# Two norms' weights: from the turned activations into the raw weight matrices

## The chip, the cores and the metric

One Trainium2 chip, the program on all 8 cores, one batch element on each. The metric is the device time of one execution in microseconds (us), that of the slowest core. The work is in float32; every product of two float32 matrices is made of three matmuls on rounded parts (fp32r), explained below.

## The reference, cut to what matters

Per core, x is 512 tokens by 512 channels (T, C), the context 512 by 512.

```python
x = x + tanh(g_xattn) * cross_attention(layernorm(x), ctx)         # 16 heads of 32
h = layernorm(x)
h = h + attention(rmsnorm(h, w_ln1))       # causal, 16 heads, 32 plain + 32 rotary
x = x + tanh(g_ffn) * (h + moe(rmsnorm(h, w_ln2)))

def rmsnorm(x, w):  return w * (x / sqrt(mean(x * x) + EPS))
def attention(x):   q = x @ Wq; ckv = x @ Wkva                     # 64 latents + 32 rotary
                    kv = ckv[:64] @ Wkvb; ...; return y @ Wo
def moe(x):         shared(x) + sum over top 2 of 8: p_e * (silu(x @ Wg[e]) * (x @ Wu[e])) @ Wd[e]
```

All 8 routed experts are computed for all tokens, weighted with p_e or 0. Widths are 256 inside an expert. What the change rests on is that (w * n) @ W is n @ (w[:, None] * W): the norm's weight can sit on the rows of the matrices behind it. Those are Wq and Wkva for w_ln1, and Wgate, Wg, Wu for w_ln2.

## The kernel before, in words

**Layout and parts.** P is 128 partitions, TT = 4 token tiles, KC = 4 channel tiles, G = 4 groups of four heads, I = 256, GU = 2 * KC * I = 2048 columns of gate and up weights of an expert. A matrix that TensorE multiplies is kept as a main part (rounded to fp32r by a ScalarE copy) and a rest (value minus main part, made by VectorE or POOL). `split_sum` (L43, its matmuls at L51) sums main*main, rest*main and main*rest.

**Stages.** First the cross attention ("a"), to about 140 us: its group loop alternates scores, maxima, exponentials on ScalarE (L498) and the weighing matmuls. Then the first turn: x is summed up and normalised tile by tile on VectorE and POOL (L766 to L774, L353, L356), TensorE transposes each tile into one PSUM bank, 128 channels a time (L1204), and the bank becomes the matrix `xT`. Then latents, queries, keys, values of the causal attention ("b") and its group loop, to about 282 us. Then the second turn: sum (L857), square (L603), mean (L862), power and scaling (L408, L411), transposes (L1280) and the matrix `oT`. Last the expert loop: STEPS = 9 steps, the shared expert first. A step multiplies gate, up and, for the expert before, down weights.

**Where w_ln1 and w_ln2 sit now.** Channels lie on partitions in the turned matrix, so the norm's weight is one scalar per partition and channel tile, `w1[:, k]` or `w2[:, k]`. ScalarE copies the bank in KC = 4 parts of 128x128, each scaled by its column (L544 in the first turn, L596 in the second, inside `y_mains`), and VectorE makes the rests in four parts, `scaled_rests` (L797). TensorE waits for `h_rest` and `y_rest`, counted in parts: half of them let it start on the first 256 tokens, all of them on the rest. At the second turn ScalarE's program is square of tile t (L603), then the copy of tile t - 2, and so on.

**TensorE in the gaps.** `keep_clock` (L988) runs a few matmuls ahead of each tile's transposes. Behind the last transposes of the first turn come the latents in two halves (L51, 12 matmuls each), behind those of the second turn the first 256 tokens of the shared expert's gate (24 matmuls), then the logits (L1296, 12), the other 256 tokens (24), and the up product (24).

**Raw weights.** SP loads them in a fixed order. `lat_raw` (with `kva_raw` in it) and `bq_raw[1]` share one buffer of `stage`, `wp_raw` and `bq_raw[0]` the other. ScalarE makes the main parts in the group loop of attention a: Wkva at group 1 (L531), the first half of Wq at group 2 and the second at group 3 (L536), each waiting for its load. POOL makes the rests at the end of its part of each group (L333, L340). The experts' gate and up weights come into two buffers in turn (`gu_raw`), ScalarE copies them (`gu_main_of`, L571), VectorE makes the rest (L842). A load of expert n waits until the rest of expert n - 2 is made.

**POOL's program** is one list in order: constants, weight rests, the bias, then for each group of attention a `normalise` (L325) of the group before, `output_rest` (L318) and a weight rest. At the last group ScalarE's copy L436 waits for `normalise`, its own weight copy L536 stands behind, and the exponentials behind that. Then the first turn, the rotary parts (L365 to L370), and for each group of attention b `output_rest`, and four times `trim` (two affine selects each, L382, that zero what the mask hides; TensorE waits for them before it weighs the tile, L1083), with a rest of Wo or `normalise` between. Then the second turn, and in the expert loop one rest of the hidden matrix a step (L417).

Of the kernel before, what the change touches and what calls it, by code (L numbers as in the profile page):

```python
# [14 lines left out]
P = 128  # L15
# [54 lines left out]
def build(nc, ctx, x, ctx_in, g_xattn, g_ffn, w_k, w_q, w_v, w_p, b_proj, w_ln1, w_bq, w_latent, w_wo, w_ln2,  # L70
# [81 lines left out]
    banks = ctx.enter_context(nc.psum_tensor("banks", [P, 8, 512], F32))  # L152
    bank = [banks[:, n, :] for n in range(8)]
    CTX_TURN_BANK, X_TURN_BANK, A_OUT_BANK = (4, 5, 6, 7), (4, 5, 6, 7), (4, 5, 0, 1)
    B_TURN_BANK, B_OUT_BANK, Y_BANK = (2, 3, 6, 7), (4, 5, 2, 3), (0, 1, 6, 7)
# [49 lines left out]
    gu_in, d_in = [sem(f"gu_in{n}") for n in range(2)], [sem(f"d_in{n}") for n in range(2)]  # L205
    gu_main, gu_rest, d_main, d_rest = sem("gu_main"), sem("gu_rest"), sem("d_main"), sem("d_rest")
    gate_sum, up_sum, silu_done, hidden_done = sem("gate_sum"), sem("up_sum"), sem("silu_done"), sem("hidden_done")
    hid_main, hid_rest, down_sum, added = sem("hid_main"), sem("hid_rest"), sem("down_sum"), sem("added")
# [64 lines left out]
    def _(pool):  # L273
# [33 lines left out]
        for t in range(TT):  # L307
# [3 lines left out]
        nc.gpsimd.iota(expert[:], pattern=[[1, E]], base=0, channel_multiplier=0,  # L311
                       allow_small_or_imprecise_dtypes=True).then_inc(const_ready, 1)
        pool.wait_ge(wgate_main, 1)
        nc.gpsimd.tensor_tensor(wgate[:, 1], gate_raw[:], wgate[:, 0].bitcast(F32), ALU.subtract).then_inc(wgate_rest, 1)
# [12 lines left out]
        def wp_rest_of():  # L327
            pool.wait_ge(wp_main, 1)
            nc.gpsimd.tensor_tensor(a_wp[:, 1], wp_raw, a_wp[:, 0].bitcast(F32), ALU.subtract).then_inc(wp_rest, 1)

        def lat_weight_rests():
            pool.wait_ge(kv_main, 2)
            nc.gpsimd.tensor_tensor(b_kva[:, 1], kva_raw, b_kva[:, 0].bitcast(F32), ALU.subtract).then_inc(kv_rest, 1)  # L333
            nc.gpsimd.tensor_tensor(b_kvb[:, 1], kvb_raw, b_kvb[:, 0].bitcast(F32), ALU.subtract).then_inc(kv_rest, 1)
# [8 lines left out]
        pool.wait_ge(res_ready, TT)  # L343
        for g in range(G):
            if g:
                normalise(a, g - 1)
                output_rest(a, g - 1)
            (wp_rest_of, lat_weight_rests, lambda: bq_rest_of(0), lambda: bq_rest_of(1))[g]()
# [42 lines left out]
        for g in range(G):  # L391
            if g > 1:
                output_rest(b, g - 2)
            for n in range(TT):
                trim(g, n)
                if g == 0 and n < 2:
                    rope_rest_of(G - 1 + n)
                if g == 1:
                    wo_rest_of(n)
                if g and n == (1 if g == G - 1 else 2):  # L400
                    normalise(b, g - 1)
                if g == G - 1 and n == 2:
                    output_rest(b, g - 1)
# [9 lines left out]


        for n in range(STEPS):
            pool.wait_ge(hid_main, n + 1)
            nc.gpsimd.tensor_tensor(hT[:, n % 2, 1], hidden, hT[:, n % 2, 0].bitcast(F32),  # L417
                                    ALU.subtract).then_inc(hid_rest, 1)

    @block.scalar  # L420
    def _(act):
# [62 lines left out]
        for t in range(TT - 1):  # L484
            v_copy(a, A_BANK, t)
        act.wait_ge(gate_in, 16)
        nc.scalar.activation(wgate[:, 0], gate_raw[:], ACT.Copy).then_inc(wgate_main, 1)
# [36 lines left out]
        for g in range(G):  # L524
            for k in range(TT):
                exps(a, g, k, False)
                if k == (1 if g == G - 1 else 3) and g:
                    output_main(a, g - 1)
                if k == 1 and g == 1:
                    act.wait_ge(raw_in[0], 16)  # L530
                    nc.scalar.activation(b_kva[:, 0], kva_raw, ACT.Copy).then_inc(kv_main, 1)  # L531
                    nc.scalar.activation(b_kvb[:, 0], kvb_raw, ACT.Copy).then_inc(kv_main, 1)
                if k == 1 and g >= 2:

                    act.wait_ge(raw_in[g - 1], 16)
                    nc.scalar.activation(b_wq[:, 0, 2 * g - 4:2 * g - 2],  # L536
                                         bq_raw[g - 2].rearrange("p (k c) -> p k c", k=2), ACT.Copy).then_inc(bq_main, 1)
# [3 lines left out]
        for t in range(TT):  # L541
            act.wait_ge(h_turned, t + 1)
            for k in range(KC):
                nc.scalar.activation(xT[:, 0, k, t * P:(t + 1) * P], bank[B_TURN_BANK[t]][:, k * P:(k + 1) * P],  # L544
                                     ACT.Copy, scale=w1[:, k:k + 1]).then_inc(h_main, 1)

# [19 lines left out]
        def gu_main_of(n):  # L566

            act.wait_ge(gu_in[n % 2], 16 * (n // 2 + 1))
            if n >= 2:
# [23 lines left out]
        def y_mains(t):  # L593
            act.wait_ge(y_turned, t + 1)
            for k in range(KC):
                nc.scalar.activation(oT[:, 0, k, t * P:(t + 1) * P], bank[Y_BANK[t]][:, k * P:(k + 1) * P], ACT.Copy,  # L596
                                     scale=w2[:, k:k + 1]).then_inc(y_main, 1)

# [32 lines left out]
    def _(dve):  # L631
# [159 lines left out]

        def scaled_rests(dst, banks_of, w, main, rest, t):

            dve.wait_ge(main, (t + 1) * KC)
            at = slice(t * P, (t + 1) * P)
            for k in range(KC):
                nc.vector.scalar_tensor_tensor(out=dst[:, 1, k, at], in0=bank[banks_of[t]][:, k * P:(k + 1) * P],  # L797
                                               scalar=w[:, k:k + 1], in1=dst[:, 0, k, at].bitcast(F32), op0=ALU.mult,
                                               op1=ALU.subtract).then_inc(rest, 1)

# [9 lines left out]
        for t in range(TT):  # L810
            scaled_rests(xT, B_TURN_BANK, w1, h_main, h_rest, t)

# [68 lines left out]
        for t in range(TT):  # L881
            scaled_rests(oT, Y_BANK, w2, y_main, y_rest, t)
        for t in range(TT):
# [64 lines left out]
    def _(pe):  # L948
# [289 lines left out]
        for half in range(2):  # L1238
            at = slice(half * HALF, (half + 1) * HALF)
            pe.wait_ge(h_rest, (half + 1) * TT * KC // 2)  # L1240
            last = split_sum(pe, bank[LAT_BANK][:, at], lambda a_, k: b_kva[:, a_, k, 0:P], lambda a_, k: xT[:, a_, k, at],
# [41 lines left out]
        def wide(n, up, first=0, end=T):  # L1283

            w, at = expert_w[n % 2], up * KC * I
            for j in range(IC):
                last = split_sum(pe, banks[:, IC * up + j, first:end],
                                 lambda a_, k: w[:, a_, at + k * I + j * P:at + k * I + (j + 1) * P],
                                 lambda a_, k: oT[:, a_, k, first:end], range(KC))
# [21 lines left out]
        for n in range(STEPS):  # L1311
# [3 lines left out]
            if n == 0:  # L1315

                pe.wait_ge(y_rest, TT * KC // 2)
                wide(0, 0, 0, HALF)
                pe.wait_ge(wgate_rest, 1)
                pe.wait_ge(y_rest, TT * KC)  # L1320
                logits()
# [80 lines left out]
```

## Time and profile before

| | us |
|---|---|
| median of 3 runs | 448.22 (447.62 to 494.12) |
| the profiled execution's own time | 448.47 |
| its span on the slowest core (core 0) | 446.8 |
| spans of the eight cores | 440.0 to 446.8 |
| busy: PE / DVE / ACT / POOL | 410.7 / 233.7 / 161.4 / 130.9 |

PE is TensorE, DVE VectorE, ACT ScalarE, POOL GpSimd, SPq the queue of SyncE; PEld is TensorE's loading of weights. A row "PE banks L51 x24" is 24 matmuls that line 51 issued into PSUM. In square brackets stands how long the engine was idle before the row, and for whom it waited. The granted clock is TensorE's, as a share of full speed.

### The profile page before, as it was taken

To read this page: it belongs to the slowest core of one execution; us is meant where nothing else is said; L and a number is where in the kernel's file an instruction comes from. 1 tells how busy PE (TensorE), PEld (TensorE's weight loads), DVE (VectorE), ACT (ScalarE), POOL (GpSimd) and SP (SyncE) were. 2 spreads that over 40 slices of the span, in tenths; PEclk is the share of its full clock that TensorE was granted. 3 is DMA by queue.
4 is the path that set the end of the run, shared out by engine and by line. 5 is a ranking of instruction groups with operands and counts; after the bars stand their busy time and mean duration, and the time that the engine had idled before them with its cause. 6 is when DMAs were issued, how large, how long until landed. Compare 5 with 4: busy or idle time off the path is not lost.

```text
span 446.8 us, 7133 instructions; the slowest of 8 cores (440.0 to 446.8 us)
## 1 busy us (share of the span) xinstructions
PE 410.7 (92%) x3030; PEld 283.4 (63%) x3030; DVE 233.7 (52%) x415; ACT 161.4 (36%) x226; POOL 130.9 (29%) x124
## 2 busy tenths in 40 slices
PE   2789879999989598997999998999999999999997
PEld 2567554444346376775464654678888888888885
DVE  0484345597635835653363637786536335435414
ACT  1355114566562324114233543446314314313110
POOL 1239330014462934335145225312202202202201
PEclk9999969999999999999799999999999999999999
DMA  7941020002000000005100000603430331210002
GB/s 159 328 149 61 10 96 0 1 2 95 1 2 0 0 2 0 1 1 179 59 3 1 3 1 1 235 1 131 152 141 13 129 141 41 101 48 0 1 2 94
DMA packets 5600, 26.70 MB, mean 60 GB/s; under 512 B 896, under 2 KB 896, under 8 KB 3648
## 3 DMA queue, kind: packets, MB, share of 16 engines
q1 hardware_dynamic: 5328, 25.97, 17.3%
q8 instruction: 24, 0.39, 0.4%
q0 software_dynamic: 240, 0.27, 0.2%
q14 instruction: 8, 0.07, 0.0%
HBM read 25.19 MB, written 1.05 MB: 59 GB/s over the span
## 4 chain that ended last, share of the span: by engine, by line
PE 78%; DVE 6%; POOL 6%; ACT 4%; issue 3%; DMA 2%; SPq 0%; ACTq 0%; POOLq 0%; DVEq 0%
PE banks L51 45%; PE banks L1001 10%; PE banks L1009 7%; PE banks L1083 5%; PE banks L1096 5%; PE banks L1105 3%; DMA stage<-in_ctx 2%; DVE neg_max L692 2%; POOL prob L356 1%; ACT prob L498 1%; PE banks L1013 1%; POOL arena L302 1%; POOL prob L382 1%; DVE o_norm L715 1%; PE banks L1296 1%
## 5 line engine op out<-in xcount | busy, mean ns | idle before, releaser
L51 PE MATMUL banks<-oT,arena 128*128 128x512 f32 (+1 forms) x456 | 100.1, 378 | 0.1
L692 DVE TENSOR_REDUCE neg_max<-banks 128x1 f32<-128x512 f32 (+3 forms) x128 | 69.0, 585 | 46.0 <-PE banks L1013 30.8
L51 PEld LDWEIGHTS banks<-oT,arena 128*128 128x128 f32 x456 | 82.4, 188 | 16.4 <-issue 0.3
L498 ACT ACTIVATE prob<-banks 128x1024 f32<-128x1024 f32 (+3 forms) x64 | 54.2, 862 | 75.5 <-PE banks L1001 75.3
L1009 PE MATMUL banks<-qk 32*128 32x512 f32 (+2 forms) x384 | 60.8, 402 | 0.2
L417 POOL TENSOR_TENSOR xT<-prob,xT 128x1024 fp32r<-128x1024 f32 x9 | 21.7, 2408 | 123.9 <-ACT xT L628 123.9
L1001 PE MATMUL banks<-qk 32*128 32x512 f32 (+2 forms) x384 | 51.8, 400 | 6.6 <-ACT prob L498 4.0
L1001 PEld LDWEIGHTS banks<-qk 32*128 32x128 f32 x384 | 28.3, 187 | 41.6 <-ACT prob L498 20.7
L51 PE MATMUL banks<-arena,xT 128*128 128x512 f32 x216 | 50.3, 389 | 0.0
L51 PEld LDWEIGHTS banks<-arena,xT 128*128 128x128 f32 x216 | 40.5, 188 | 8.4
L51 PE MATMUL banks<-xT,arena 128*128 128x512 f32 (+1 forms) x180 | 43.3, 394 | 2.4 <-ACT v L432 1.1
L51 PEld LDWEIGHTS banks<-xT,arena 128*128 128x128 f32 x180 | 32.8, 196 | 10.5 <-ACT v L432 1.9
L940 DVE TENSOR_TENSOR prob<-banks,prob 128x1024 f32<-128x1024 f32 x9 | 11.0, 1224 | 52.0 <-PE banks L51 52.0
L1009 PEld LDWEIGHTS banks<-qk 32*128 32x128 f32 x384 | 34.0, 187 | 5.7 <-DVE neg_max L692 3.1
L929 DVE SCALAR_TENSOR_TENSOR x_tok<-banks,sums,x_tok 128x512 f32<-128x512 f32 x32 | 24.0, 751 | 16.2 <-PE banks L51 15.2
L1083 PE MATMUL banks<-prob,v 128*32 128x512 f32 (+3 forms) x256 | 29.6, 535 | 0.4 <-POOL prob L382 0.4
L382 POOL TENSOR_SCALAR_AFFINE_SELECT prob<-prob 128x256 f32<-128x256 f32 x32 | 14.3, 451 | 52.8 <-ACT prob L498 52.7
L1096 PE MATMUL banks<-prob,ones 128*32 128x512 f32 (+3 forms) x256 | 29.0, 525 | 0.9 <-POOL prob L382 0.9
L628 ACT ACTIVATE xT<-prob 128x1024 fp32r<-128x1024 f32 x9 | 9.6, 1062 | 47.8 <-DVE prob L940 47.8
L1105 PE MATMUL banks<-arena,oT 128*128 128x512 f32 x96 | 23.6, 397 | 2.5 <-DVE oT L735 2.5
L715 DVE RECIPROCAL o_norm<-sums 128x128 f32<-128x128 f32 (+1 forms) x18 | 21.8, 1210 | 7.4 <-ACT sums L521 7.4
L1105 PEld LDWEIGHTS banks<-arena,oT 128*128 128x128 f32 x96 | 17.6, 188 | 9.5 <-DVE oT L735 3.3
(160 smaller groups left out, 534.5 us busy)
## 6 DMA issues: line engine op xcount, KB each, us to landing
stage<-in_experts SPq DMA_DIRECT2D x5, 1024.0 KB, 5.8
v<-in_experts SPq DMA_DIRECT2D x4, 1024.0 KB, 5.8
sums<-in_experts SPq DMA_DIRECT2D x5, 512.0 KB, 3.6
stage<-in_Wq SPq DMA_DIRECT2D x2, 1024.0 KB, 6.0
prob<-in_experts SPq DMA_DIRECT2D x4, 512.0 KB, 3.7
stage<-in_ctx SPq DMA_DIRECT2D x2, 512.0 KB, 6.9
prob<-in_W_k SPq DMA_DIRECT2D x2, 512.0 KB, 11.1
x_tok<-in_x SPq DMA_DIRECT2D x1, 1024.0 KB, 13.1
```

The lines of the kernel that those rows point to most:

```text
L51: last = pe.matmul(out, stationary(a, k), moving(b, k), start=(n == 0), stop=(n == 3 * len(chunks) - 1))
L382: nc.gpsimd.affine_select(out=tile, in_=tile, compare_op=ALU.is_ge, fill=0.0, base=0, pattern=[[0, 2], [1, P]], channel_multiplier=-1).the ...
L417: nc.gpsimd.tensor_tensor(hT[:, n % 2, 1], hidden, hT[:, n % 2, 0].bitcast(F32), ALU.subtract).then_inc(hid_rest, 1)
L498: nc.scalar.activation(prob[:, k % 2, 2 * p:2 * p + 2, q0:], banks[:, 2 * p:2 * p + 2, at:at + T - q0], ACT.Exp, scale=(D2 if causal else ...
L692: nc.vector.tensor_reduce(neg_max_of[:, h:h + 1, t], bank[at][:, 0:(t + 1) * P if causal else T], AX_X, ALU.max, negate=True).then_inc(s.m ...
L715: last = nc.vector.reciprocal(o_norm[:, at], sum_out[:, at])
L929: nc.vector.scalar_tensor_tensor(out=x_tok[:, t], in0=banks[:, 4 + t, :], scalar=share, in1=x_tok[:, t], op0=ALU.mult, op1=ALU.add).then_i ...
L1001: return pe.matmul(to, *terms[n], start=(n == 0), stop=(n == len(terms) - 1))
L1009: return pe.matmul(to[:, 0:width], *terms[n], start=(n == 0), stop=(n == len(terms) - 1 and not causal), skip_group_check=causal)
L1083: last = pe.matmul(bank[PV_BANK][head(h), first:], v[:, k, c:c + HD], prob[:, place % 2, h, first:], start=(place == 0), stop=(place == TT ...
L1096: last = pe.matmul(bank[SUM_BANK][head(h), first:], ones[:], prob[:, place % 2, h, first:], start=(place == 0), stop=(place == TT - 1), sk ...
L1105: product = pe.matmul(bank[out_bank[t]], oT[:, a_, g, t * P:(t + 1) * P], w[:, b_, g, :], start=(g == 0 and n == 0), stop=(g == G - 1 and ...
```

## The change

POOL multiplies w_ln1 into the raw Wkva and Wq and w_ln2 into the raw Wgate, Wg and Wu, in place, before ScalarE and VectorE split them. The copies and rests of the turned matrices take a whole bank each and no longer scale; the counts that TensorE waits for are cut to one a tile. So that one POOL instruction scales both the gate and up rows of a channel tile, the host puts their columns side by side for each k, and `wide` finds them there. The scales of the experts stand one step ahead of their use and more: expert 0's in group 2 of attention b, expert 1's behind the second turn, expert n + 2's at the start of step n.

```diff
+    tiles_of = lambda n: bank[n].rearrange("p (k c) -> p k c", k=KC)
...
+    w_scaled, gate_scaled, gu_scaled = sem("w_scaled"), sem("gate_scaled"), sem("gu_scaled")
...
+        pool.wait_ge(small_in, 6 * 16)
+        pool.wait_ge(gate_in, 16)
+        for k in range(KC):
+            last = nc.gpsimd.tensor_scalar(gate_raw[:, k], gate_raw[:, k], w2[:, k:k + 1], 1.0, ALU.mult, ALU.mult)
+        last.then_inc(gate_scaled, 1)
         pool.wait_ge(wgate_main, 1)
...
+        def scale_latent():
+            pool.wait_ge(raw_in[0], 16)
+            for k in range(KC):
+                last = nc.gpsimd.tensor_scalar(kva_raw[:, k], kva_raw[:, k], w1[:, k:k + 1], 1.0, ALU.mult, ALU.mult)
+            last.then_inc(w_scaled, 1)
+        def scale_queries(m):
+            pool.wait_ge(raw_in[m + 1], 16)
+            for k in range(2):
+                part = bq_raw[m][:, k * 2 * C:(k + 1) * 2 * C]
+                last = nc.gpsimd.tensor_scalar(part, part, w1[:, 2 * m + k:2 * m + k + 1], 1.0, ALU.mult, ALU.mult)
+            last.then_inc(w_scaled, 1)
+        def scale_gate_up(n):
+            pool.wait_ge(gu_in[n % 2], 16 * (n // 2 + 1))
+            for k in range(KC):
+                part = gu_raw[n % 2][:, k * 2 * I:(k + 1) * 2 * I]
+                last = nc.gpsimd.tensor_scalar(part, part, w2[:, k:k + 1], 1.0, ALU.mult, ALU.mult)
+            last.then_inc(gu_scaled, 1)
...
         for g in range(G):
+            if g == 1:
+                scale_latent()
+            elif g > 1:
+                scale_queries(g - 2)
             if g:
                 normalise(a, g - 1)
                 output_rest(a, g - 1)
...
             if g > 1:
                 output_rest(b, g - 2)
+            if g == 2:
+                scale_gate_up(0)
...
+        scale_gate_up(1)
         for n in range(STEPS):
+            if n < STEPS - 2:
+                scale_gate_up(n + 2)
             pool.wait_ge(hid_main, n + 1)
...
-        act.wait_ge(gate_in, 16)
+        act.wait_ge(gate_scaled, 1)
...
-                    act.wait_ge(raw_in[0], 16)
+                    act.wait_ge(w_scaled, 1)
...
-                    act.wait_ge(raw_in[g - 1], 16)
+                    act.wait_ge(w_scaled, g)
...
-            for k in range(KC):
-                nc.scalar.activation(xT[:, 0, k, t * P:(t + 1) * P], bank[B_TURN_BANK[t]][:, k * P:(k + 1) * P],
-                                     ACT.Copy, scale=w1[:, k:k + 1]).then_inc(h_main, 1)
+            nc.scalar.activation(xT[:, 0, :, t * P:(t + 1) * P], tiles_of(B_TURN_BANK[t]), ACT.Copy).then_inc(h_main, 1)
...
-            act.wait_ge(gu_in[n % 2], 16 * (n // 2 + 1))
+            act.wait_ge(gu_scaled, n + 1)
...
-        def scaled_rests(dst, banks_of, w, main, rest, t):
-            dve.wait_ge(main, (t + 1) * KC)
+        def turned_rest(dst, banks_of, main, rest, t):
+            dve.wait_ge(main, t + 1)
             at = slice(t * P, (t + 1) * P)
-            for k in range(KC):
-                nc.vector.scalar_tensor_tensor(out=dst[:, 1, k, at], in0=bank[banks_of[t]][:, k * P:(k + 1) * P],
-                                               scalar=w[:, k:k + 1], in1=dst[:, 0, k, at].bitcast(F32), op0=ALU.mult,
-                                               op1=ALU.subtract).then_inc(rest, 1)
+            nc.vector.tensor_tensor(dst[:, 1, :, at], tiles_of(banks_of[t]), dst[:, 0, :, at].bitcast(F32),
+                                    ALU.subtract).then_inc(rest, 1)
...
-            pe.wait_ge(h_rest, (half + 1) * TT * KC // 2)
+            pe.wait_ge(h_rest, (half + 1) * TT // 2)
...
-            w, at = expert_w[n % 2], up * KC * I
+            w, at = expert_w[n % 2], up * I
-                                 lambda a_, k: w[:, a_, at + k * I + j * P:at + k * I + (j + 1) * P],
+                                 lambda a_, k: w[:, a_, at + 2 * k * I + j * P:at + 2 * k * I + (j + 1) * P],
```

The second turn's copy (`y_mains`) and the waits for `y_rest` change in the same way.

## Rows read from the trace of the kernel before

**Rows 1.** The chain that ended last: by engine (page), and its last long piece.
```profile
PE 78%; DVE 6%; POOL 6%; ACT 4%; issue 3%; DMA 2%; SPq 0%; ACTq 0%; POOLq 0%; DVEq 0%
...
301.83 141.72 PE banks L51 x624
```

**Rows 2.** Timeline, first turned matrix, last tile: start us, us, engine, line.
```profile
156.29 0.66 PE L1204 MATMUL banks<-ident,prob 128*128 128x128 f32 x4 [1.12 <-POOL prob L356]
...
156.70 1.67 PE L51 MATMUL banks<-xT,arena 128*128 128x256 f32 x12
...
156.98 1.14 ACT L544 ACTIVATE xT<-banks,w 128x128 fp32r<-128x128 f32 x4 [1.57 <-PE banks L1204]
...
158.16 1.13 DVE L797 SCALAR_TENSOR_TENSOR xT<-banks,w,xT 128x128 fp32r<-128x128 f32 x4 [1.58 <-ACT xT L544]
...
159.34 3.99 PE L51 MATMUL banks<-xT,arena 128*128 128x256 f32 x22 [0.96 <-DVE xT L797]
```

**Rows 3.** Timeline, second turned matrix, last two tiles.
```profile
288.60 1.12 ACT L596 ACTIVATE oT<-banks,w 128x128 fp32r<-128x128 f32 x4
...
289.60 0.64 ACT L603 ACTIVATE prob<-stage 128x512 f32<-128x512 f32 x1
...
289.61 0.69 POOL L411 TENSOR_SCALAR prob<-stage,ssq 128x512 f32<-128x512 f32 x1
...
290.36 0.15 DVE L862 TENSOR_SCALAR ssq<-ssq 128x1 f32<-128x1 f32 x1 [1.49 <-ACT prob L603]
...
290.60 0.55 POOL L408 TENSOR_TENSOR ssq<-ssq,mhalf 128x1 f32<-128x1 f32 x1 [0.30 <-DVE ssq L862]
...
291.99 0.66 PE L1280 MATMUL banks<-ident,prob 128*128 128x128 f32 x4 [0.51 <-POOL prob L411]
...
292.73 3.10 PE L51 MATMUL banks<-oT,arena 128*128 128x256 f32 x24
```

**Rows 4.** Groups by form: line, engine, shapes, count | busy us, mean ns | idle before.
```profile
L458 ACT ACTIVATE ctxT<-banks 128x512 fp32r<-128x512 f32 x4 | 2.1, 603 | 8.6 <-PE banks L957 8.6
...
L640 DVE TENSOR_TENSOR ctxT<-banks,ctxT 128x512 fp32r<-128x512 f32 x4 | 2.5, 684 | 8.3 <-ACT ctxT L458 8.3
...
L304 POOL TENSOR_SCALAR sums<-sums,tgx 128x512 f32<-128x512 f32 x1 | 0.7, 706 | 0.0
...
L411 POOL TENSOR_SCALAR prob<-stage,ssq 128x512 f32<-128x512 f32 x4 | 2.8, 690 | 0.4
...
L356 POOL TENSOR_SCALAR prob<-x_tok,mv,stat 128x512 f32<-128x512 f32 x4 | 8.3, 2076 | 0.4
```

**Rows 5.** Timeline of POOL, ScalarE and VectorE, first attention, last two groups.
```profile
110.11 1.90 ACT L536 ACTIVATE arena<-stage 128x2048 fp32r<-128x2048 f32 x1
...
115.52 1.28 POOL L325 TENSOR_TENSOR o_norm<-sums,o_norm 128x512 f32<-128x512 f32 x1 [9.49 <-DVE o_norm L715]
...
120.56 4.74 POOL L340 TENSOR_TENSOR arena<-stage,arena 128x1024 fp32r<-128x1024 f32 x2
...
124.44 3.35 DVE L715 RECIPROCAL o_norm<-sums 128x512 f32<-128x512 f32 x1 [3.69 <-ACT sums L521]
...
127.93 1.28 POOL L325 TENSOR_TENSOR o_norm<-sums,o_norm 128x512 f32<-128x512 f32 x1 [2.63 <-DVE o_norm L715]
```

**Rows 6.** One VectorE line: ns min/median/max of its instructions, first and last start.
```profile
L837 DVE TENSOR_SCALAR stage<-x_tok,mv,stat x4: 448/623/1501, 270.2 to 271.6; 128x512 f32<-128x512 f32 x4
```

**Rows 7.** Timeline, second attention, start of its third group.
```profile
243.09 0.41 POOL L382 TENSOR_SCALAR_AFFINE_SELECT prob<-prob 128x256 f32<-128x256 f32 x1 [0.67 <-ACT prob L498]
...
246.73 0.43 PE L1083 MATMUL banks<-prob,v 128*32 128x128 f32 x8
```

**Rows 8.** Expert loop: a POOL group by form, and loads from issue to landing.
```profile
L417 POOL TENSOR_TENSOR xT<-prob,xT 128x1024 fp32r<-128x1024 f32 x9 | 21.7, 2408 | 123.9 <-ACT xT L628 123.9
...
v<-in_experts SPq DMA_DIRECT2D x4, 1024.0 KB, 5.8
```

**Rows 9.** Stretch 207 to 221 us: busy us of PE, PEld, DVE, ACT, POOL; clock, DMA share, GB/s.
```profile
207.00:221.00 14.00, 12.22 (x127) 6.16 (x119) 4.26 (x7) 5.36 (x5) 2.90 (x5) 0.76 0.33 114
```

More of the change, by code:

```diff
@@ L594, in y_mains @@
             act.wait_ge(y_turned, t + 1)
-            for k in range(KC):
-                nc.scalar.activation(oT[:, 0, k, t * P:(t + 1) * P], bank[Y_BANK[t]][:, k * P:(k + 1) * P], ACT.Copy,
-                                     scale=w2[:, k:k + 1]).then_inc(y_main, 1)
+            nc.scalar.activation(oT[:, 0, :, t * P:(t + 1) * P], tiles_of(Y_BANK[t]), ACT.Copy).then_inc(y_main, 1)
         for t in range(TT + 1):
@@ L790, in _ @@
         nc.vector.tensor_scalar(stat[:, 0], mv[:, :, 1], EPS, None, ALU.add).then_inc(var_ready, 1)
-        def scaled_rests(dst, banks_of, w, main, rest, t):
-            dve.wait_ge(main, (t + 1) * KC)
+        def turned_rest(dst, banks_of, main, rest, t):
+            dve.wait_ge(main, t + 1)
             at = slice(t * P, (t + 1) * P)
-            for k in range(KC):
-                nc.vector.scalar_tensor_tensor(out=dst[:, 1, k, at], in0=bank[banks_of[t]][:, k * P:(k + 1) * P],
-                                               scalar=w[:, k:k + 1], in1=dst[:, 0, k, at].bitcast(F32), op0=ALU.mult,
-                                               op1=ALU.subtract).then_inc(rest, 1)
+            nc.vector.tensor_tensor(dst[:, 1, :, at], tiles_of(banks_of[t]), dst[:, 0, :, at].bitcast(F32),
+                                    ALU.subtract).then_inc(rest, 1)
         def rope_of(n):
@@ L810, in _ @@
         for t in range(TT):
-            scaled_rests(xT, B_TURN_BANK, w1, h_main, h_rest, t)
+            turned_rest(xT, B_TURN_BANK, h_main, h_rest, t)
         dve.wait_ge(lat_main, 1)
@@ L881, in _ @@
         for t in range(TT):
-            scaled_rests(oT, Y_BANK, w2, y_main, y_rest, t)
+            turned_rest(oT, Y_BANK, y_main, y_rest, t)
         for t in range(TT):
@@ L1315, in _ @@
             if n == 0:
-                pe.wait_ge(y_rest, TT * KC // 2)
+                pe.wait_ge(y_rest, TT // 2)
                 wide(0, 0, 0, HALF)
                 pe.wait_ge(wgate_rest, 1)
-                pe.wait_ge(y_rest, TT * KC)
+                pe.wait_ge(y_rest, TT)
                 logits()
@@ L1375 @@
     bq = rows(a_in[f + "Wq"][:, q_columns()]).reshape(P, 2, KC * C)
-    expert = lambda g, u, d: np.concatenate([flat(g), flat(u), flat(d)], axis=1)
+    beside = lambda g, u: np.concatenate([rows(g), rows(u)], axis=2).reshape(P, -1)
+    expert = lambda g, u, d: np.concatenate([beside(g, u), flat(d)], axis=1)
     experts = [expert(a_in[f + "sWg"][0], a_in[f + "sWu"][0], a_in[f + "sWd"][0])]
```

## The prediction, made before the changed kernel was run

> **What bounds the kernel now.** I read the chain that ended last first. TensorE holds 78% of it, VectorE and POOL 6% each, ScalarE 4%, and from 301.83 us on one piece of 624 matmuls runs 141.72 us without another engine in it [rows 1]. So in the expert loop only TensorE's own work counts, and this change leaves its matmuls as they are in number and shape. What can move the end are the places where TensorE waits for a turned matrix, and every wait that the new POOL work could lengthen. I therefore read the timeline at both turns, then POOL's at each place where a multiplication is put.
>
> At the first turn the last tile's four transposes end at 156.95. TensorE goes on with the first half of the latents (12 matmuls, 156.70 to 158.37), while ScalarE copies the bank in four parts (1.14 us) and VectorE makes the rest in four (1.13 us); the second half starts at 159.34, released by VectorE, 0.96 us idle [rows 2]. At the second turn the last tile has cover: 24 matmuls from 292.73 need only tiles 0 and 1 and run 3.10 us. What is late there is the chain into the transposes: square of tile 3 on ScalarE (289.60), its mean on VectorE (290.36), power and scaling on POOL (290.60 on), transposes at 291.99 [rows 3].
>
> **The change, part by part.**
>
> First turn. A PSUM tile of 128x512 that goes out in one piece costs ScalarE 603 ns and VectorE 684 ns [rows 4], against 1.14 and 1.13 us for four parts. The shape of the new ones is the same, only their output lies in four strips of 128. New times: copy 156.98 + 0.60 = 157.58, rest from 157.62 (the same 0.04 between the two as now) to 158.31, TensorE at 158.36. The first half of the latents ends at 158.37, so the two limits meet and the gain is 159.34 - 158.37 = 0.97 us. Bounds: nothing if strips cost as much as parts, and no more than 0.97 since the first half is in front. I take 0.97, since everything behind (latents, queries, keys) is released by TensorE and moves with it. Tiles 0 to 2 gain nothing: each waits for POOL's normalisation, 2.08 us each [rows 4].
>
> Second turn. The copy of tile 0 (288.60, 1.12 us in four parts) stands ahead of the square of tile 3. In one piece it ends some 0.5 us earlier and the square starts near 289.1. POOL then becomes the limit: its scaling of tile 2 runs 289.61 to 290.30, and the power of tile 3, which waited until 290.60, can start at 290.27, the usual overlap of two POOL instructions. Gain 0.33 us [rows 3]. Tile 3's own copy and rest get 1 us faster, under the 24 matmuls, so that is worth nothing. Bounds: 0 to 0.5.
>
> POOL's multiplications. Not one of the new ones is in the trace, but the same operation is: a scale from one column per partition and an immediate 1.0, 690 ns (other output) and 706 ns (in place) for 128x512. A nearby one, with two such columns, takes 2076 ns [rows 4]. I take 0.70 for 512 columns, as the operands are the same, and keep 2.08 as the upper end. With some 0.17 us of each taken as fixed, an estimate from the 0.41 us of a trim over 256 columns [rows 7], 1024 columns are 1.2 us and 256 about 0.45.
> - Gate weights: four instructions over 8 columns, under 1 us together, behind the last addition of the bias and before a wait for ScalarE that POOL sits in for several us. Zero.
> - Latent weights: 4 x 0.45 = 1.8 us at the start of the first attention's second group, where POOL is idle for tens of us. Zero.
> - Queries 0: 2 x 1.2 = 2.4 us. POOL is free from 115.52 - 9.49 = 106.03, so it ends at 108.4, ahead of ScalarE's copy at 110.11 that now waits for it and ahead of the normalisation at 115.52 [rows 5]. Zero, 1.7 us to spare.
> - Queries 1: 2.4 us from 125.30 (end of the two rests, 120.56 + 4.74) to 127.7. The normalisation at 127.93 stands right behind, and it is on the path: ScalarE's output copy and weight copy, then the exponentials wait for it. It has 0.2 us to spare [rows 5]. Zero; 0.15 us if 1024 columns cost 2 x 0.70.
> - Gate-up 0: 4 x 0.70 = 2.8 us. POOL is free at 243.09 - 0.67 = 242.42, so it ends at 245.2; the two trims behind it, 0.41 us each, end at 246.0. TensorE weighs that tile at 246.73 [rows 7]. Zero, 0.7 us to spare.
> - Gate-up 1: 2.8 us behind POOL's last scaling (291.61 in the new time), to 294.4. ScalarE's copy of these weights now waits for that, 0.7 us later than today; TensorE reaches gate-up 1 only after 24 + 12 + 24 + 24 matmuls of the first expert, past 307 us. Zero.
> - Gate-up 2 to 8: 2.8 us each while POOL is idle 123.9 us over its nine rests of 2.4 us, nearly 14 us each; the load takes 5.8 us and is issued a step before [rows 8]. The copy that waits for it comes a step later. Zero.
>
> The moved columns of the gate-up weights change only addresses, and the loads keep their sizes.
>
> VectorE and POOL together. Both slow each other in this trace: four equal VectorE scalings (L837) took 448 to 1501 ns while POOL had trims and a normalisation beside them [rows 6]. The place where that would hurt is Queries 1, since VectorE's reciprocal runs over the same stretch, 124.44 to 127.79. But the last 0.86 us of POOL's two rests lay under that reciprocal, and the pair took 4.74 us, 2.37 each [rows 5], close to the 2.41 us of the same shape in the loop [rows 8]; so no blocking shows. The Trainium skill (SBUF — State Buffer, Who interferes with whom) states that a VectorE instruction with at most one SBUF input and outside the two-port modes does not contend with GpSimd, while one with two SBUF inputs, or in such a mode, makes the second one to issue block until the first is done. By that rule the reciprocal, with one input, lets the multiplications through, and the sum stays; were it one of the blocking kind, the sum would be that of rival B.
>
> **Sum.** 0.97 + 0.33 = 1.3 us off the profiled 448.47 us (span 446.8 and 1.7 us around it), so 447.2 us. The median shown is 448.22 us, 0.25 lower; by the same difference the forecast is 446.9 us, 0.3% faster. A measurement of this kernel tells about 2% from no change, so this counts as no change.
>
> **Rivals.**
> A. POOL's multiplications cost what L356 costs, 2.08 us per 512 columns (8.3 us for four, the same for two of 1024). For it: it is the same instruction with a column operand. Against it: the rows with the immediate 1.0. It decides once Queries 1 takes more than 2.6 us or Gate-up 0 more than 3.5. Price: Queries 0 ends at 114.3, 4.2 us behind the copy at 110.11; Queries 1 at 133.6, 5.7 us behind 127.93; Gate-up 0 and two trims at 251.5, 4.8 us behind 246.73; Gate-up 1 holds ScalarE until 301.8 with the logits' copy behind it, some 1.4 us. Together 16.1 - 1.3 = 14.8, so 461.7 us (3.3% slower).
> B. The reciprocal holds POOL off until 127.79. Then Queries 1 ends at 130.2 and the normalisation is 2.3 us late, on the path: 446.9 + 2.3 = 449.2 us. For it: L837's 1501 ns. Against it: the undisturbed rests.
> C. The first turn's gain does not come, because an output in strips costs as much as four parts, or because another wait behind it ends at the same time as before. Then only the 0.33 is left, 447.9 us. Against it: what follows hangs on TensorE.
> D. The clock. From 207 to 221 us the granted clock of the slowest core is 0.76 on average (between the two levels, 1.2 and 2.4 GHz), after a wait of TensorE for ScalarE; 14 x 0.24 = 3.4 us of full speed are lost there [rows 9]. All stages ahead of it move by 1 us. If that stretch went, the kernel would win up to 3.4 more (443.5 us); if it grew by half, it would lose 1.7 (448.6 us). Nothing in the change touches the wait that leads into it.
>
> **Chances.** The forecast 0.66, A 0.03, B 0.06, C 0.13, D 0.12 (both ways). The range leaves out A and the far end of D, and takes in B and C: 445.2 to 449.3 us. Faster by over 2% needs 9 us, which no case gives: 0.01. Slower by over 2% is A: 0.03. Within 2%: 0.96.
>
> **What would show it.** Right: one ScalarE and one VectorE group of 128x512 at each turn near 0.6 and 0.7 us, TensorE idle before the second half of the latents down from 0.96 to about 0, POOL scalings near 0.7 us for 512 columns, POOL's busy time up by some 30 us in all (9 x 2.8, 2 x 2.4, and 2 for the small ones), the normalisation of the last group still released by VectorE, and an expert loop as long as now. Wrong: a normalisation at 128 us that starts when POOL's multiplications end, a TensorE wait for trims near 246 us, a ScalarE wait for POOL at 110 us, or one in the loop.

## The result and the profile after

The changed kernel takes 445.34 us in the median of 20 runs (443.76 to 447.80), the kernel before 447.19 us in 20 as well. The ratio is 0.9959, 95% interval 0.9942 to 0.9975: 1.8 us less, between 1.1 and 2.6. The forecast was 1.3 us less. Executions in which the cores of one die ran at a lower granted clock than the others (up to 497 us) are left out of all ratios. A second measurement (e12, below) gave 446.02 us and 0.9962 (0.9940 to 0.9983).

The page of the changed kernel (slowest core, span 443.0 us) has the same matmuls and the same picture of the chain, with the busy times:

```profile
PE 409.4 (92%) x3030; PEld 283.2 (64%) x3030; DVE 234.6 (53%) x391; ACT 157.6 (36%) x202; POOL 182.9 (41%) x172
...
PE 78%; POOL 6%; DVE 6%; ACT 4%; issue 3%; DMA 2%; SPq 0%; ACTq 0%; POOLq 0%; DVEq 0%
```

POOL has 52.0 us more to do (182.9 against 130.9) and holds no larger share of the chain [rows 1].

**First turn.** The timeline of the last tile, in the order start, duration, engine, line:

```profile
154.71 0.66 PE L1237 MATMUL banks<-ident,prob 128*128 128x128 f32 x4 [1.12 <-POOL prob L390]
...
155.12 7.24 PE L51 MATMUL banks<-xT,arena 128*128 128x256 f32 x41
...
155.40 0.60 ACT L582 ACTIVATE xT<-banks 128x512 fp32r<-128x512 f32 x1 [2.10 <-PE banks L1237]
...
156.03 0.69 DVE L831 TENSOR_TENSOR xT<-banks,xT 128x512 fp32r<-128x512 f32 x1 [2.01 <-ACT xT L582]
...
156.77 5.39 PEld L51 LDWEIGHTS banks<-xT,arena 128*128 128x128 f32 x30 [0.19 <-DVE xT L831]
```

The copy takes 0.60 us and the rest 0.69 us, and TensorE goes from the transposes through both halves of the latents in one piece. POOL's tile still releases the transposes as before; the row with 0.96 us idle [rows 2] is gone, and only the loader of weights still waits 0.19 us.

**Second turn.** The last tiles:

```profile
285.57 0.58 ACT L632 ACTIVATE oT<-banks 128x512 fp32r<-128x512 f32 x1
...
286.05 0.62 ACT L638 ACTIVATE prob<-stage 128x512 f32<-128x512 f32 x1
...
286.58 0.69 POOL L447 TENSOR_SCALAR prob<-stage,ssq 128x512 f32<-128x512 f32 x1
...
286.86 1.28 DVE L831 TENSOR_TENSOR oT<-banks,oT 128x512 fp32r<-128x512 f32 x2
...
287.24 0.55 POOL L444 TENSOR_TENSOR ssq<-ssq,mhalf 128x1 f32<-128x1 f32 x1
...
288.63 0.66 PE L1313 MATMUL banks<-ident,prob 128*128 128x128 f32 x4 [0.19 <-POOL prob L447]
...
289.04 3.11 PE L51 MATMUL banks<-oT,arena 128*128 128x256 f32 x24
```

Counted from POOL's first power of this turn (285.21 before, 282.18 now) the square of tile 3 starts at 3.87 us, where it was 4.39, its power at 5.06 (5.39), the transposes at 6.45 (6.78) and the 24 matmuls at 6.86 (7.52) [rows 3]. The last step gains 0.66 us, twice what the transposes gain.

**POOL's own program.** The places of the multiplications:

```profile
104.42 2.24 POOL L350 TENSOR_SCALAR stage<-stage,w 128x1024 f32<-128x1024 f32 x2
...
123.69 2.21 POOL L350 TENSOR_SCALAR stage<-stage,w 128x1024 f32<-128x1024 f32 x2
...
126.36 1.27 POOL L332 TENSOR_TENSOR o_norm<-sums,o_norm 128x512 f32<-128x512 f32 x1 [0.45 <-DVE o_norm L750]
...
239.41 2.71 POOL L358 TENSOR_SCALAR stage<-stage,w 128x512 f32<-128x512 f32 x4
...
242.06 0.78 POOL L416 TENSOR_SCALAR_AFFINE_SELECT prob<-prob 128x256 f32<-128x256 f32 x2
...
352.18 5.80 POOL L358 TENSOR_SCALAR stage<-stage,w 128x512 f32<-128x512 f32 x4
```

Queries 0 ends at 106.66. Queries 1 ends at 125.90, and the normalisation at 126.36 still waits 0.45 us for VectorE. Gate-up 0 and its two trims end at 242.84, and TensorE weighs that tile at 243.70, without a wait. In the expert loop four instructions take 5.8 us, not 2.8. One line's instructions (ns, min/median/max), and VectorE's L917, which is L884 of the kernel before (744 ns then), tell why:

```profile
L358 POOL TENSOR_SCALAR v<-v,w x16: 689/693/3774, 288.5 to 370.5; 128x512 f32<-128x512 f32 x16
...
L917 DVE SCALAR_TENSOR_TENSOR x_tok<-stage,tgf,x_tok x4: 1173/1176/1218, 290.6 to 293.9; 128x512 f32<-128x512 f32 x4
```

Alone, an instruction is 0.69 us. The long ones lie beside VectorE's rests of an expert's weights (L875 over 2048 columns and L880 over 1024 right behind it, each with both inputs in SBUF) and end some 0.6 us after them: in the 5.80 us above one takes 2.82 us beside L875 and the next 1.65 us beside L880. The two that took 3.77 us lay under the end of one and the whole of the other. Beside the four above, VectorE ran:

```profile
353.50 2.29 DVE L875 TENSOR_TENSOR arena<-v,arena 128x2048 fp32r<-128x2048 f32 x1
355.71 1.71 DVE L880 TENSOR_TENSOR arena<-sums,arena 128x1024 fp32r<-128x1024 f32 x1
```

That is what the Trainium skill (SBUF — State Buffer, Who interferes with whom) describes for a VectorE instruction with two SBUF inputs beside a GpSimd one that reads SBUF; this trace agrees, in both directions (L917 now takes 1176 ns).

**Stages on all cores.** Marks in the timelines cut each core's execution into stages. Three of them agree on all eight cores to within 0.1 us, so single profiles of different kernels can be compared there far below the noise of the whole time. All are differences of start times: "latents" from POOL's last power of the first turn to the start of the second half of the latents, "trim" from the same mark to the first trim (L382), "second turn" from POOL's first power of it to the 24 matmuls.

| kernel | latents | trim | second turn |
|---|---|---|---|
| before | 5.85 | 39.54 | 7.52 |
| changed | 4.87 | 38.56 | 6.86 |

So the two turns give 0.98 + 0.66 = 1.64 us, inside the measured 1.1 to 2.6. From the first hidden rest of the expert loop to the last, the time is 125.1 us on all cores in both kernels. The rest of the span differs from core to core in both. From POOL's very first power (L296 before, L298 after) to its first power of the first turn it takes 119.7 to 120.5 us before and 119.6 to 120.5 after; from the first trim to POOL's power of the second turn 89.3 to 92.6 us before and 89.4 to 92.2 after. In these two stages a cost or a gain of a few tenths would not be seen.

### The profile page after: what moved, and what is told of

It is laid out like the page before. It is cut to its first block, busy times and chain, and to the rows that moved or that the text cites. A ratio compares the mean times of both kernels' runs of the same rounds, so it can differ in the third digit from the quotient of the medians.

```text
span 443.0 us, 7134 instructions; the slowest of 8 cores (438.9 to 443.0 us)
## 1 busy us (share of the span) xinstructions
PE 409.4 (92%) x3030; PEld 283.2 (64%) x3030; DVE 234.6 (53%) x391; ACT 157.6 (36%) x202; POOL 182.9 (41%) x172
## 4 chain that ended last, share of the span: by engine, by line
PE 78%; POOL 6%; DVE 6%; ACT 4%; issue 3%; DMA 2%; SPq 0%; ACTq 0%; POOLq 0%; DVEq 0%
PE banks L51 45%; PE banks L1034 11%; PE banks L1042 7%; PE banks L1116 5%; PE banks L1129 5%; PE banks L1138 3%; DMA stage<-in_ctx 2%; POOL prob L390 1%; ACT prob L537 1%; DVE neg_max L727 1%; PE banks L1046 1%; POOL arena L304 1%; POOL prob L416 1%; DVE o_norm L750 1%; PE banks L1329 1%
## 5 line engine op out<-in xcount | busy, mean ns | idle before, releaser
L51 PEld LDWEIGHTS banks<-oT,arena 128*128 128x128 f32 x456 | 82.5, 188 | 16.1
L358 POOL TENSOR_SCALAR stage<-stage,w 128x512 f32<-128x512 f32 x20 | 26.6, 1349 | 0.6 <-DMA stage<-in_experts 0.6
L332 POOL TENSOR_TENSOR o_norm<-sums,o_norm 128x512 f32<-128x512 f32 x6 | 7.8, 1308 | 44.6 <-DVE o_norm L750 44.6
```

The source lines that it names most:

```text
L51: last = pe.matmul(out, stationary(a, k), moving(b, k), start=(n == 0), stop=(n == 3 * len(chunks) - 1))
L358: last = nc.gpsimd.tensor_scalar(part, part, w2[:, k:k + 1], 1.0, ALU.mult, ALU.mult)
```

## The experiments

The theory after the result: all of the gain is the turns', and POOL's multiplications cost nothing. The rivals: something else in the change pays or costs; or POOL's work pushes back at one of the two places with little room.

**Neither turn, and nothing but the turns.** e1 keeps the multiplications and goes back to four parts, e2 leaves out the multiplications and keeps the short turns.

```diff
# e1, both turns; the rests in the same way
-            nc.scalar.activation(xT[:, 0, :, t * P:(t + 1) * P], tiles_of(B_TURN_BANK[t]), ACT.Copy).then_inc(h_main, 1)
+            for k in range(KC):
+                last = nc.scalar.activation(xT[:, 0, k, t * P:(t + 1) * P], bank[B_TURN_BANK[t]][:, k * P:(k + 1) * P], ACT.Copy)
+            last.then_inc(h_main, 1)
# e2
-                scale_latent()
-                scale_queries(g - 2)
-                scale_gate_up(0)
-        scale_gate_up(1)
-                scale_gate_up(n + 2)
```

> POOL's multiplications stay, both turned matrices leave their banks in four copies and four rests again (without a scale). Theory: the multiplications cost nothing on the path and the whole gain is the turns', so this is the time of the kernel before, ratio 0.999 to 1.001, with TensorE idle 0.9 to 1.0 us again before the second half of the latents. Rival (the multiplications push something back, or the gain has another source than the turns): a ratio at least 0.002 away from 1 on either side.

> No multiplication by the norms' weights anywhere (w_ln1 and w_ln2 are left out of the result), turned tiles leave in one copy and one rest. Theory: the time of the changed kernel, ratio 0.995 to 0.997 to the kernel before, and the stretches of both turns as long as in the changed kernel to 0.05 us. Rival (POOL's work costs something, for instance at 124 us or in the expert loop through its blocking of VectorE): faster than the changed kernel by 0.5 us or more, with the difference at one of these places.

e2 came as the theory has it: ratio 0.9956 (0.9939 to 0.9973), trim 38.58, second turn 6.86, expert loop 125.1, and 119.6 to 120.5 us up to the first turn, as with the multiplications. POOL's 52 us cost nothing on the path that these marks or the ratio can show. e1 did not: 0.9965 (0.9943 to 0.9987), with latents 5.24, trim 38.96, and the second turn at 6.86, all of its gain still there. The four parts by themselves were thus the smaller share of what the old kernel paid for in the first turn, and none of it in the second. The groups by form show it, first of the kernel before, then of e1:

```profile
L544 ACT ACTIVATE xT<-banks,w 128x128 fp32r<-128x128 f32 x16 | 4.6, 367 | 7.0 <-PE banks L1204 7.0
...
L797 DVE SCALAR_TENSOR_TENSOR xT<-banks,w,xT 128x128 fp32r<-128x128 f32 x16 | 4.4, 340 | 2.7 <-ACT xT L544 2.7
```

```profile
L843 DVE TENSOR_TENSOR xT<-banks,xT 128x128 fp32r<-128x128 f32 x16 | 3.4, 281 | 3.1 <-ACT xT L583 3.1
...
L583 ACT ACTIVATE xT<-banks 128x128 fp32r<-128x128 f32 x16 | 3.1, 282 | 8.1 <-PE banks L1250 8.1
```

A part of 128x128 without a scale takes ScalarE 282 ns and VectorE 281 ns, where the scaled parts took 367 and 340 ns; four come to 0.79 and 0.88 us against 1.14 and 1.13 [rows 2].

**One turn each.** e3 has four unscaled parts in the second turn only, e4 in the first only.

> As the changed kernel, but the second turn in four copies and four rests. Theory: keeps the 1.0 us of the first turn and gives back the second's, 0.65 us, so 446.2 us where the kernel before has 447.2 (ratio 0.998), and TensorE starts the 24 matmuls of the first expert some 0.65 us later after POOL's first power of this turn (7.5 against 6.9 us). If only ScalarE's copy mattered there, as forecast, it would be 0.33 us.

> As the changed kernel, but the first turn in four copies and four rests. Theory: loses the 1.0 us of the first turn and keeps the second's 0.65 us: 446.5 us where the kernel before has 447.2 (ratio 0.9985), TensorE idle 0.9 to 1.0 us before the second half of the latents. Rival (the first turn's gain is given back behind it, before the second turn): as fast as the changed kernel.

These two ran beside e1, so their expectations come from the theory that e1 refutes, and miss in the same way. e3: 0.9958 (0.9936 to 0.9981), trim 38.57, second turn 6.87, so parts cost nothing there. e4: 0.9975 (0.9958 to 0.9992), latents 5.25, trim 38.96, second turn 6.86, so parts without a scale cost 0.39 us in the first turn, not 1.0. The intervals of e1, e3 and e4 overlap; it is the stages that tell them apart.

**The scale or the count.** In e1 two things had gone from each part: the column that scales it, and the semaphore's count behind it. e6 puts back the column alone in the first turn (a column of ones), e7 the counts alone. In the second turn e6 has ScalarE's old copies with VectorE's new rest, e7 the other way round.

```diff
# e6, first turn (ScalarE; VectorE's four rests scaled by the same column)
+                last = nc.scalar.activation(..., ACT.Copy, scale=ones[:, 0:1])
+            last.then_inc(h_main, 1)
# e7, first turn (VectorE's four rests counted one by one, too)
+                last = nc.scalar.activation(..., ACT.Copy).then_inc(h_main, 1)
```

> First turn: four copies and four rests, each scaled by a column of ones, but one count a tile on each engine. Second turn: ScalarE as in the kernel before (four copies scaled by a column, a count for each), VectorE one rest. First turn, theory 1 (the column operand makes the parts dear): as in the kernel before, second half of the latents 5.8 us after POOL's last power, parts near 367 and 340 ns. Theory 2 (the count on every part makes them dear): 5.24 us, as in the kernel with parts and without a scale, parts near 282 ns. Second turn: ScalarE's copies set only the chain into the transposes, so 7.19 us from POOL's first power to the 24 matmuls (before 7.52, changed 6.86).

> First turn: four copies and four rests without a scale, but a count on each of them. Second turn: ScalarE one copy, VectorE as in the kernel before (four rests scaled by a column, a count for each). First turn, theory 1 (the column operand): 5.24 us from POOL's last power to the second half of the latents; theory 2 (the counts): 5.85 us. Second turn: the rests of tiles 0 and 1 are a limit of their own for the 24 matmuls; they start near 4.7 us and take 2.3 us, so 6.95 to 7.0 us, against 7.52 before and 6.86 in the changed kernel. If only the chain into the transposes counted, 6.86 us.

| kernel | latents | trim | second turn |
|---|---|---|---|
| e6: column, no counts; old copies, new rest | 5.85 | 39.56 | 7.20 |
| e7: counts, no column; new copy, old rests | 5.25 | 38.95 | 6.97 |

The groups by form, first e6, then e7:

```profile
L583 ACT ACTIVATE xT<-banks,ones 128x128 fp32r<-128x128 f32 x16 | 4.6, 369 | 7.0 <-PE banks L1249 7.0
...
L841 DVE SCALAR_TENSOR_TENSOR xT<-banks,ones,xT 128x128 fp32r<-128x128 f32 x16 | 4.4, 338 | 2.7 <-ACT xT L583 2.7
```

```profile
L839 DVE TENSOR_TENSOR xT<-banks,xT 128x128 fp32r<-128x128 f32 x16 | 3.4, 280 | 3.1 <-ACT xT L583 3.1
...
L583 ACT ACTIVATE xT<-banks 128x128 fp32r<-128x128 f32 x16 | 3.1, 282 | 8.1 <-PE banks L1252 8.1
```

The column makes ScalarE's part dear, by about 87 ns, and the counts cost nothing: e7 has the marks of e1. On VectorE the scaled part costs about 60 ns more, but there the instruction changes with the column (SCALAR_TENSOR_TENSOR in place of TENSOR_TENSOR), and no run tells the two apart. Each of e6 and e7 was run once; what counts is that their marks agree on all eight cores. The Trainium skill (ScalarE: Activation LUTs, What ACT_TABLE_LOAD costs) states some 93 ns for each column operand of an ACTIVATE; the 369 - 282 = 87 ns here agree with it. In the second turn the 24 matmuls have two limits, as e6 and e7 show one at a time: the chain into the transposes (7.20 with the old copies) and VectorE's rests of tiles 0 and 1 (6.97 with the old rests). Before, both were late at once: the old copy put off the mean of tile 3, which stands ahead of the rests in VectorE's queue, and the rests came after it, eight for tiles 0 and 1 and then those of tile 2:

```profile
290.43 2.67 DVE L797 SCALAR_TENSOR_TENSOR oT<-banks,w,oT 128x128 fp32r<-128x128 f32 x10
```

The eighth ends at 292.58, and the 24 matmuls start at 292.73, 7.52 us after POOL's first power; the transposes alone would have let them start at about 7.2, as e6 does.

**POOL late at the two narrow places.** e5 issues the multiplications of Queries 1 and Gate-up 0 twice.

```diff
+                if m == 1:
+                    nc.gpsimd.tensor_scalar(part, part, w1[:, 2 * m + k:2 * m + k + 1], 1.0, ALU.mult, ALU.mult).then_inc(again, 1)
+                    pool.wait_ge(again, k + 1)
...
+                if n == 0:
+                    nc.gpsimd.tensor_scalar(part, part, w2[:, k:k + 1], 1.0, ALU.mult, ALU.mult).then_inc(again, 1)
+                    pool.wait_ge(again, k + 3)
```

> The second half of Wq and expert 0's gate and up weights are multiplied twice by their norm's weight (the result has it squared there), which adds two instructions of 1.1 us at 124 us and four of 0.69 us at 240 us. Theory (both stand ahead of work on the path, with 0.45 us and about 0.7 us to spare in the changed kernel): the normalisation of the third group starts 1.8 to 1.9 us later than VectorE's reciprocal allows, released by POOL's own queue, and TensorE's weighing at the start of the third group of the second attention waits about 2.1 us for the trims; some 3.9 us in all. Rival (POOL's work there is not on the path at all): the stage to the first power of the first turn is as long as before, 119.6 to 120.5 us.

The one run took 453.92 us against 447.89 for the kernel before beside it, so some 8 us over the changed kernel, not 3.9. The timeline of its slowest core:

```profile
116.98 4.74 POOL L377 TENSOR_TENSOR arena<-stage,arena 128x1024 fp32r<-128x1024 f32 x2
...
126.31 1.29 POOL L333 TENSOR_TENSOR o_norm<-sums,o_norm 128x512 f32<-128x512 f32 x1
...
131.02 0.50 PE L1041 MATMUL banks<-qk 32*128 32x512 f32 x2 [3.01 <-ACT prob L544]
```

The normalisation starts 4.6 us after the two rests end, 1.9 later than in the changed kernel (2.67), without a wait for VectorE, as expected. But the stage from POOL's very first power to its first power of the first turn grew from 119.6 to 120.5 us to 123.1 to 124.7, by 3.6 us between the medians of the cores. TensorE's wait for the exponentials is 3.0 us long on all cores (1.0 in the changed kernel), and behind it the granted clock falls. By stretch (busy us of PE, PEld, DVE, ACT, POOL, then clock, DMA share, GB/s):

```profile
110.00:125.00 15.00, 15.00 (x133) 6.62 (x127) 8.38 (x9) 8.32 (x10) 10.44 (x7) 1.00 0.01 2
...
130.00:140.00 10.00, 8.57 (x49) 2.78 (x50) 0.83 (x1) 3.82 (x5) 4.68 (x2) 0.66 0.00 0
```

From 130 to 140 us it is 0.66 on this core, between the two levels of 1.2 and 2.4 GHz. It is 0.66 on three cores, whose stage takes 124.6 to 124.7 us, and 0.83 on the other five, with 123.1 to 123.7 us; the changed kernel has 1.00 there on all eight. The second place goes the same way: the wait for the trims is 2.2 us,

```profile
PE banks L1123 <- POOL prob L423: 2.2, 1, 2.2
```

as expected, and the stage from the first trim to the second turn grows to 92.3 to 97.7 us, by about 4 between the medians of the cores; the clock from 240 to 280 us is 0.91 to 0.96 by core, where the changed kernel has 1.00. So the multiplications do stand on ground that matters, with about the room that was worked out, and in this run being late there cost about twice the lateness.

**What makes POOL's scaling dear.**

```diff
-                last = nc.gpsimd.tensor_scalar(kva_raw[:, k], kva_raw[:, k], w1[:, k:k + 1], 1.0, ALU.mult, ALU.mult)
+                last = nc.gpsimd.tensor_scalar(kva_raw[:, k], kva_raw[:, k], w1[:, k:k + 1], ones[:, 0:1], ALU.mult, ALU.mult)
```

> Only the scaling of the latent weights changes: the second factor is a column of ones in place of the immediate 1.0. Rival A's condition: if a second column is what makes POOL's normalisation take 2.08 us, each of these four over 256 columns takes 1.0 us or more in place of 0.49 us. If it is the subtraction or the operands' places, they stay near 0.49 us. The time stays that of the changed kernel either way, since POOL is idle there for 35 us.

```profile
L390 POOL TENSOR_SCALAR prob<-x_tok,mv,stat 128x512 f32<-128x512 f32 x4 | 8.3, 2075 | 0.4
...
L342 POOL TENSOR_SCALAR stage<-stage,w,ones 128x256 f32<-128x256 f32 x4 | 2.2, 557 | 0.0
```

557 ns, where the immediate takes 480. A second column adds 0.08 us, it does not triple. So two columns alone do not make L356 (here L390) take 2.08 us. Its subtraction or something else of its operands is left; no run shows which. One run took 446.01 us.

**Beyond the change.** The trace after shows two things that now stand out: at the first turn POOL's 2.07 us a tile sets the pace, and at 207 us TensorE idles while ScalarE waits for the load of Wo and copies it ahead of the exponentials. e9 has VectorE normalise tiles 2 and 3, e10 copies Wo two steps later, e11 does both, and e12 is the changed kernel, timed with them.

```diff
# e9 (POOL's own scaling only for t < 2)
+        dve.wait_ge(h_ready, 2)
+        for t in (2, 3):
+            dve.wait_ge(rms_ready, t + 1)
+            nc.vector.tensor_scalar(xn[:, t], x_tok[:, t], mv[:, t, 0:1], stat[:, 5, t:t + 1],
+                                    ALU.subtract, ALU.mult).then_inc(h_ready, 1)
-LN_KEEP, Y_KEEP = (0, 3, 4, 4), (0, 3, 2, 2)
+LN_KEEP, Y_KEEP = (0, 3, 4, 0), (0, 3, 2, 2)
# e10
-                if k == 1 and g == 0:
+                if k == 3 and g == 0:
                     act.wait_ge(wo_in, 16)
```

> Beyond the change: VectorE, not POOL, normalises tiles 2 and 3 of the first turn (0.45 to 0.6 us each by the rows of its own scalings, against 2.07 us), and the four matmuls that keep TensorE busy ahead of tile 3 go. Theory (with the turned copies short, POOL's 2.07 us per tile sets the pace of the turn): the first latents start 1.9 us earlier, ratio 0.991 to 0.993 to the kernel before. Rival (VectorE has no room there, its sums and rests come later and give it back): ratio as the changed kernel's, 0.996.

> Beyond the change: ScalarE copies Wo two exponential steps later, so that it does not wait for the load in front of the exponentials. Theory (that wait idles TensorE for about 2 us, and on some cores a stretch of lower clock follows it): the stage from the first trim to POOL's power of the second turn, 89.4 to 92.2 us by core in the changed kernel, gets 1 to 3 us shorter and the same on all cores, ratio 0.990 to 0.994. Rival (the copy's 1.9 us is what idles TensorE, wherever it stands): the stage stays and only its place moves, ratio 0.996.

> Both of the above. Theory: the gains add up, ratio 0.985 to 0.990 to the kernel before.

> The changed kernel again, timed beside these on the same chip. Theory: ratio 0.996 to the kernel before (1.64 us of the two turns), within 0.994 to 0.998.

| kernel | median us | ratio to before (95%) | first power to first trim | first trim to second turn, by core |
|---|---|---|---|---|
| e12, the changed kernel | 446.02 | 0.9962 (0.9940 to 0.9983) | 47.2 | 89.3 to 92.8 |
| e9 | 442.99 | 0.9902 (0.9867 to 0.9937) | 44.9 | 89.2 to 92.3 |
| e10 | 442.14 | 0.9869 (0.9836 to 0.9901) | 47.2 | 88.2 to 88.3 |
| e11 | 440.24 | 0.9829 (0.9797 to 0.9860) | 44.9 | 88.2 to 88.3 |

In e9, VectorE's scalings take 0.54 us (timeline of core 3), both tiles are transposed together, and the latents begin 2.07 us earlier after POOL's first power than in the changed kernel (9.76 against 11.83):

```profile
150.24 0.54 DVE L847 TENSOR_SCALAR prob<-x_tok,mv,stat 128x512 f32<-128x512 f32 x1
...
151.22 0.55 DVE L847 TENSOR_SCALAR prob<-x_tok,mv,stat 128x512 f32<-128x512 f32 x1 [0.44 <-POOL stat L387]
...
151.66 1.04 PE L1243 MATMUL banks<-ident,prob 128*128 128x128 f32 x8
...
153.11 9.26 PE L51 MATMUL banks<-xT,arena 128*128 128x256 f32 x51 [0.41 <-DVE xT L832]
```

In e10 the stage from the first trim to the second turn is 1.0 to 4.6 us shorter and the same on all cores. The stretch from 200 to 225 us of core 7, e12 first, then e10:

```profile
200.00:225.00 25.00, 21.79 (x289) 12.28 (x285) 8.13 (x18) 9.04 (x12) 8.55 (x13) 0.86 0.30 106
```

```profile
200.00:225.00 25.00, 23.56 (x347) 14.28 (x349) 11.64 (x24) 10.34 (x14) 10.27 (x15) 1.00 0.30 107
```

Clock 0.86 against 1.00. In e12 the clock of this stretch is 0.86 on one core, 0.93 on three and 1.00 on four, in e10 1.00 on all eight: the lower clock behind that wait, in the kernel before as well [rows 9], goes with the wait, but the wait does not bring it on every core. On the cores that had 1.00 the stage gets 1.0 to 1.1 us shorter, on the others 3.4 to 4.6. All three ratios came below their expected ranges (e9 0.991 to 0.993, e10 0.990 to 0.994, e11 0.985 to 0.990), but their intervals reach into these ranges, so the ratios alone do not say that the gains were taken too small. The stages say it of two: in e9 the latents begin 2.07 us earlier where 1.9 were expected, and in e10 up to 4.6 us went where 1 to 3 were expected. e11 is 5.8 us faster than the changed kernel beside it and the fastest here, faster than both.

## Why the prediction was right, and where a step missed

The forecast was 1.3 us less, the measurement 1.8 (1.1 to 2.6), the stages give 1.64. The size and the place of the gain were right; one term of the sum was too small, and one was right for less than half of its reason. The time itself, 445.34 us, is 1.6 below the forecast of 446.9 and close to the lower end of the range (445.2): 1.0 of that is the base, 448.22 in the first three runs and 447.19 in 20.

- **First turn, 0.97 us:** 0.98 measured. The working (603 and 684 ns for a whole bank) held to 0.01 us. The reason was incomplete: I put it all down to one piece instead of four, although the 603 and 684 ns that I took for the new copy and rest are of instructions without a scale [rows 4]. 0.58 of the gain is the scale that went, since unscaled parts already give trim 38.96, and only 0.40 is the single piece.
- **Second turn, 0.33 us with bounds 0 to 0.5:** 0.66 measured, outside the bounds. The step that failed is the sentence that POOL becomes the limit for this turn: it does for the transposes (0.33, as forecast), but the 24 matmuls also waited for VectorE's rests of tiles 0 and 1, which held them a further 0.33 us. The chain that ended last, which I followed, leads through the transposes and does not show a second limit that ends almost with them. Rows 3 had the sign of it: the transposes end at 292.65 and the matmuls start at 292.73, 0.74 us after the transposes' start, and 0.41 us after it in the new trace.
- **POOL's multiplications, zero on the path:** right, by e2. 1024 columns took 1.12 us (1.2 forecast), 256 took 0.48 (0.45), four of 512 took 2.7 (2.8). Queries 1 kept 0.45 us of room (0.2 forecast), Gate-up 0 0.86 (0.7).
- **POOL's busy time, up by some 30 us:** it is 52. The blocking by VectorE in the expert loop was not in it: 36 instructions over 512 columns took 45 us, where 36 x 0.69 is 25. The 14 us of cover for each expert took it whole.
- **Rival A:** did not happen, and what spoke for it was weak, too: a second column does not make the instruction three times as long (e8). Its way of hurting was right, and its price was low: in e5 lateness at these places costs about double, and the clock falls behind both. Its time was also added up wrongly: 446.9 already has the 1.3 us off, so 16.1 us more is 463.0, not 461.7.
- **Rival B:** did not happen; the pair at 123.69 took 2.21 us under the reciprocal, which ran from 122.85 for 3.35 us, and the pair at 104.42 took 2.24.
- **Rival C:** did not happen. **Rival D:** the stretch stayed, and its stage took 89.4 to 92.2 us by core, much as before. It was a matter of a wait, as said, and e10 shows the size.

The groups that the text named showed up:

```profile
L350 POOL TENSOR_SCALAR stage<-stage,w 128x1024 f32<-128x1024 f32 x4 | 4.4, 1128 | 0.0
...
L831 DVE TENSOR_TENSOR xT<-banks,xT 128x512 fp32r<-128x512 f32 x4 | 2.7, 682 | 3.5 <-ACT xT L582 3.5
...
L582 ACT ACTIVATE xT<-banks 128x512 fp32r<-128x512 f32 x4 | 2.4, 598 | 8.7 <-PE banks L1237 8.7
...
L342 POOL TENSOR_SCALAR stage<-stage,w 128x256 f32<-128x256 f32 x4 | 1.8, 480 | 0.0
```

## What to carry to other kernels

Look at what each operand of a short instruction costs before counting instructions: here more than half of the gain in one turn and all of it in the other came with dropping a per-partition scale, not with making four instructions one. Where a matmul waits for several things, work out each one's own time; the chain that ended last names one of them, and shortening that one only uncovers the next. And price a wait of TensorE with what the clock does behind it: in the one run that showed it, a wait grown from 1 to 3 us cost about twice what it grew by, and taking one away at 207 us gave back 1.0 to 4.6 us, by core.

## What the runs showed of the hardware that was not expected

- A column operand costs about 87 ns an instruction on ScalarE (282 ns in e1, 369 in e6, for 128x128 from PSUM). On VectorE a SCALAR_TENSOR_TENSOR with a column takes 60 ns more than a TENSOR_TENSOR (281 ns in e1, 340 before). A semaphore count on each instruction cost nothing that shows (e7).
- POOL's scaling with one column and an immediate takes 0.69 us for 512 columns, with a second column 0.08 us more over 256, but 2.08 us for subtract and multiply over 512; VectorE does that one in 0.54 us.
- Beside two VectorE rests in a row, each with two SBUF inputs, one POOL instruction of 0.69 us took 3.77 us; beside one of 2048 columns it took 2.82 us.
- Around and after a wait of 3.0 us on TensorE the granted clock from 130 to 140 us was 0.66 on three cores and 0.83 on five (e5), and with the Wo wait gone it was 1.00 on all eight cores from 200 to 225 us (e10), where with it it was 0.86 to 1.00 (e12).
